# A state-space block and a gated FFN on one core: the residual in pieces, norm scales, sums of squares and low-rank inputs moved

## What was changed

The residual of a batch is added one token block at a time, one block behind each gated output of the last step, instead of all four at once; the statistics of the mid norm then follow behind the fourth. GpSimd computes the scale of the attention norm of batch 0 behind the third gate's weights, and that of the mid norm behind the low parts of y of the last step's third part; VectorE normalises for the FFN behind the first sum of squares of that part. In the last step TensorE does the sums of squares behind the second output product, and the banks go in that order; in its fourth part ScalarE rounds y's high part before the second squares. In the FFN, the weight slice of batch 1's low-rank input (`A`) comes ahead of the last but one w2 slice of batch 0, and ScalarE takes the last w2 of batch 0 before it scales that low-rank input. For the very last tile, the low-rank part of w2 is made before `up` and not behind it. The two last scale vectors are both computed ahead of the last additions.

```diff
--- before.py
+++ after.py
@@ -92,10 +92,10 @@
             every += [("w1", b, o), ("w3", b, o), ("aux", b, o)]
             if (b, o) == (0, 0):
                 every.append(("B2", b, o))
+            if o + 1 == OT and b + 1 < BATCH:
+                every.append(("A", b + 1, 0))
             if o:
                 every.append(("w2", b, o - 1))
-        if b + 1 < BATCH:
-            every.append(("A", b + 1, 0))
         every.append(("w2", b, OT - 1))
     return every
 
@@ -234,7 +234,8 @@
                         slices.insert(1, ("turn", 1, 0))
                     order += slices
                     if c >= 2 and w is not None:
-                        order += [("ssq", w, c - 2), ("out", w, O_AT[c][1])]
+                        last = [("ssq", w, c - 2), ("out", w, O_AT[c][1])]
+                        order += last if t < LAST else last[::-1]
             for b in range(BATCH):
                 order.append(("A", b, 0))
                 for o in range(OT):
@@ -549,6 +550,8 @@
                 if c < 2:
                     for n, s in enumerate(ring):
                         advance(ahead_of(s))
+                        if (t, c, n) == (LAST, 0, 2):
+                            norm_scale(("attn", 0))
                         if (t, c, n) == (LAST, 1, 1):
                             y_low(w, 0, 0)
                         if n == 1 and v is not None:
@@ -568,6 +571,8 @@
                     if w is not None:
                         y_low(w, z, 0)
                         y_low(w, z, 1)
+                        if (t, c) == (LAST, 2):
+                            norm_scale(("mid", 0))
                         rstd(w, c - 2)
 
             pool.wait_ge(s_half, 1)
@@ -580,9 +585,7 @@
                 for c in range(NC):
                     step(t, c)
             step(LAST, 0)
-            norm_scale(("attn", 0))
             step(LAST, 1)
-            norm_scale(("mid", 0))
             step(LAST, 2)
             step(LAST, 3)
             for b in range(BATCH):
@@ -751,15 +754,19 @@
                     second_sizes(t, c, n)
                 if not ring:
                     if a is not None:
-                        for n in (a, z):
-                            squares(w, n, 0)
-                            squares(w, n, 1)
+                        squares(w, a, 0)
+                        squares(w, a, 1)
+                        if t == LAST:
+                            y_high(w, z, 0)
+                            y_high(w, z, 1)
+                        squares(w, z, 0)
+                        squares(w, z, 1)
                     if v is not None and c == 0:
                         keep_b(v)
                     if follows is not None:
                         for q in range(4):
                             clamped(*follows, q)
-                if a is not None:
+                if a is not None and t < LAST:
                     y_high(w, z, 0)
                     y_high(w, z, 1)
                 for k in waiting:
@@ -890,11 +897,12 @@
                 for o in range(OT):
                     if o + 1 < OT:
                         advance(("aux", b, o + 1))
+                    if n_tile[b, o] == BATCH * OT:
+                        advance(("w2", b, o))
                     hidden(b, o)
+                    advance(("w2", b, o))
                     if o + 1 == OT and b + 1 < BATCH:
-                        advance(("A", b + 1, 0))
                         low_high(b + 1)
-                    advance(("w2", b, o))
                     if b == 0 and o == T_MID1:
                         for kt in range(KT):
                             token_high(("mid", 1), kt, xp_bank(("T", 1, kt)))
@@ -1072,6 +1080,7 @@
                         taps(u, ring[0][2])
                     if w is not None:
                         reduced(w, O_AT[c][0])
+                    extra(0)
                     if v is not None:
                         y_half(v, c, 0)
                     if len(ring) > 1:
@@ -1185,15 +1194,14 @@
             def attn_scale(b):
                 normalise(("attn", b), lambda j: acc[:, b, j, :], lambda j: acc[:, b, j, :])
 
-            def residual(b):
-                dve.wait_ge(s_xres[b], 16 * NC)
-                dve.wait_ge(s_xn, NORMS["attn", b])
-                for j in range(NC):
-                    last = dve.tensor_tensor(acc[:, b, j, :], acc[:, b, j, :], x_ch[:, 1 + b, j, :], ALU.add)
-                last.then_inc(s_x1, 1)
+            def residual(b, j):
+                if j == 0:
+                    dve.wait_ge(s_xres[b], 16 * NC)
+                    dve.wait_ge(s_xn, NORMS["attn", b])
+                dve.tensor_tensor(acc[:, b, j, :], acc[:, b, j, :], x_ch[:, 1 + b, j, :], ALU.add).then_inc(s_x1, 1)
 
             def mid_norm(b):
-                dve.wait_ge(s_x1, b + 1)
+                dve.wait_ge(s_x1, NC * (b + 1))
                 stats(("mid", b), lambda j: acc[:, b, j, :])
 
             def mid_out(b):
@@ -1207,16 +1215,16 @@
                     attn_scale(0)
 
             def tail1(n):
-                if n == 0:
-                    residual(0)
-                if n == 1:
+                residual(0, n)
+                if n == 3:
                     mid_norm(0)
-                if n == 3:
-                    mid_out(0)
+
+            def tail2(n):
+                mid_out(0)
 
             step(LAST, 0, tail0)
             step(LAST, 1, tail1)
-            step(LAST, 2)
+            step(LAST, 2, tail2)
             add_out(NU - 1, O_AT[2][1])
             for kt in range(KT):
                 token_low(("mid", 0), kt, xp_bank(("T", 0, kt)))
@@ -1239,12 +1247,15 @@
 
             def hidden(b, o):
                 n = n_tile[b, o]
+                if n == BATCH * OT:
+                    with_low_rank(b, o)
                 dve.wait_ge(f_silu, n)
                 if n > 1:
                     dve.wait_ge(f_lo, n - 1)
                     dve.wait_ge(f_hi, n - 1)
                 dve.tensor_tensor(sg[:, 1, :], xp_bank(("w3", b, o))[:], sg[:, 0, :], ALU.mult).then_inc(f_g, 1)
-                with_low_rank(b, o)
+                if n < BATCH * OT:
+                    with_low_rank(b, o)
                 dve.wait_ge(f_hi, n)
                 flat = lambda t: t[:, n % YB, :, :].rearrange("p a n -> p (a n)")
                 dve.tensor_tensor(flat(yT_l), sg[:, 1, :], flat(yT_h).bitcast(fp32), ALU.subtract).then_inc(f_lo, 1)
@@ -1295,7 +1306,8 @@
                         attn_norm(1)
                     if b == 0 and o == 4:
                         attn_scale(1)
-                        residual(1)
+                        for j in range(NC):
+                            residual(1, j)
                         mid_norm(1)
                     if b == 0 and o == 7:
                         mid_out(1)
@@ -1308,9 +1320,8 @@
             last_part(0)
             last_part(1)
             last_less(0)
-            final_add(1, 0)
             last_less(1)
-            for j in range(1, NC):
+            for j in range(NC):
                 final_add(1, j)
 
         @block.tensor
@@ -1531,8 +1542,11 @@
                         if c + 1 < NC:
                             states(v, c)
                     if w is not None:
-                        sum_squares(w, c - 2)
+                        if t < LAST:
+                            sum_squares(w, c - 2)
                         project_out(w, O_AT[c][1])
+                        if t == LAST:
+                            sum_squares(w, c - 2)
 
             T_BANKS = [3, 5, 6, 7]
 
@@ -1581,6 +1595,8 @@
                 channels(("A", b, 0), b).then_inc(s_use, 1)
 
             def up(b, o):
+                if n_tile[b, o] == BATCH * OT:
+                    low_out(b, o)
                 for n, kind in enumerate(("w1", "w3")):
                     channels((kind, b, o), b, last=False).then_inc(s_use, 1)
                     if n == 0:
@@ -1588,7 +1604,12 @@
                         pe.wait_ge(f_lowl, b + 1)
                     mm = pe.matmul(xp_bank((kind, b, o))[:], wo_h[:, aux_at(b, o), n * P:(n + 1) * P], wo_h[:, LOW(b), :], start=False, stop=True)
                 mm.then_inc(f_up, 1)
+                if n_tile[b, o] < BATCH * OT:
+                    low_out(b, o)
+
+            def low_out(b, o):
                 n = n_tile[b, o]
+                pe.wait_ge(s_lo, n_lo["aux", b, o])
                 if n == 1:
                     pe.wait_ge(s_lo, n_lo["B2", 0, 0])
                     pe.wait_ge(s_acc, n_acc[NU - 1, 2])
```

## What the kernel has to compute

```python
x = x + _layernorm(attn(_layernorm(x)))
x = x + _layernorm(ffn(_layernorm(x)))

# attn
gate, xBC, dt = jnp.split(hidden_states @ in_proj_w.T, [INTER, INTER + CONV_DIM], axis=-1)
xBC = jax.nn.silu(depthwise_conv4(xBC) + conv_b)
x, Bm, Cm = jnp.split(xBC, [INTER, INTER + NG * SS], axis=-1)
y = _ssd(x, Bm, Cm, D, dt, dt_bias)          # chunked selective scan
yg = y * jax.nn.silu(gate)
yg_g = yg.reshape(Bsz, S, NG, GROUP)
rstd = jax.lax.rsqrt(jnp.mean(jnp.square(yg_g), axis=-1, keepdims=True) + EPS)
return ((yg_g * rstd).reshape(Bsz, S, INTER) * norm_w) @ out_proj_w.T

# ffn; _lora_linear(x, w, a, b) = x @ w.T + 2 * (x @ a.T) @ b.T
h1 = _lora_linear(x, w1, lora_A1, lora_B1)
h3 = _lora_linear(x, w3, lora_A3, lora_B3)
return _lora_linear(jax.nn.silu(h1) * h3, w2, lora_A2, lora_B2)
```

## The kernel as it stood

| | |
|---|---|
| time, median of 3 runs | 1889.59 us (1888.58 to 1889.63) |
| profiled execution, its own time | 1888.1 us |
| its span | 1886.3 us |
| PE busy | 1808.1 us, 96% |
| DVE busy | 1377.9 us, 73% |
| ACT busy | 1304.6 us, 69% |
| POOL busy | 789.2 us, 42% |
| share of PE in the chain that ended last | 77% |
| mean granted TensorE clock | 0.99 |

### Its profile

The page is one execution under the profiler, slowest core; times in us unless marked ns, Lnnn a source line. Parts: engine busy times, 40 slices in busy tenths (PEclk is TensorE's granted clock), DMA queues, the critical chain, the costliest instruction groups (busy, mean ns, idle before and its releaser), DMA issues.

```text
span 1886.3 us, 27985 instructions
## 1 busy us (share of the span) xinstructions
PE 1808.1 (96%) x9906; PEld 1466.1 (78%) x9906; DVE 1377.9 (73%) x2141; ACT 1304.6 (69%) x2532; POOL 789.2 (42%) x611
## 2 busy tenths in 40 slices
PE   6878999999999999999999999999999998899998
PEld 5657888888878888787878788888888876678786
DVE  4678877887778778887788787868787877635432
ACT  4878777796868676867788687767877775243343
POOL 2322525353434343444444343434353524446453
PEclk9999999999999999999999999999999999899999
DMA  3336433343334333534352326343533342224252
GB/s 121 136 107 196 124 118 101 123 134 112 94 124 148 107 121 101 170 101 127 101 164 85 125 75 175 93 135 93 167 105 122 105 158 82 69 74 123 77 162 67
DMA packets 134105, 222.68 MB, mean 118 GB/s; under 512 B 11600, under 2 KB 65616, under 8 KB 125520
## 3 DMA queue, kind: packets, MB, share of 16 engines
q1 hardware_dynamic: 133968, 220.91, 37.9%
HBM read 215.62 MB, written 5.24 MB: 117 GB/s over the span
## 4 chain that ended last, share of the span: by engine, by line
PE 77%; ACT 11%; DVE 4%; issue 3%; DMA 2%; POOL 2%; SPq 1%; ACTq 0%; DVEq 0%; POOLq 0%
PE bank L1364 21%; PE bank L1366 20%; PE bank L1365 20%; PE bank L1421 5%; ACT pm L686 5%; PE bank L1431 4%; PE bank L1403 3%; PE bank L1413 3%; DMA raw<-w_stream 2%; ACT sg L716 1%; ACT sw_h L617 1%; ACT L672 1%; POOL yT_l L510 1%; ACT x_ch L667 1%; DVE x_ch L919 1%
## 5 line engine op out<-in xcount | busy, mean ns | idle before, releaser
L473 POOL TENSOR_TENSOR sw_l<-raw,sw_h 128x512 fp32r<-128x512 f32 x334 | 435.7, 1310 | 799.6 <-ACT sw_h L617 799.3
L1364 PE MATMUL bank<-xT_h,sw_h 128*128 128x512 f32 x1336 | 545.2, 408 | 3.2 <-ACT x_ch L795 2.0
L1366 PE MATMUL bank<-xT_l,sw_h 128*128 128x512 f32 x1336 | 523.1, 392 | 0.0
L1365 PE MATMUL bank<-xT_h,sw_l 128*128 128x512 f32 x1336 | 522.6, 391 | 0.0
L919 DVE SCALAR_TENSOR_TENSOR x_ch<-bank,cpar,x_ch 128x511 f32<-128x511 f32 (+2 forms) x384 | 286.8, 748 | 114.1 <-ACT x_ch L667 105.0
L686 ACT ACTIVATE pm<-pm,gs 128x128 f32<-128x128 f32 x1024 | 320.2, 394 | 0.0
L1364 PEld LDWEIGHTS bank<-xT_h,sw_h 128*128 128x128 f32 x1336 | 252.6, 189 | 65.5 <-issue 13.3
L1365 PEld LDWEIGHTS bank<-xT_h,sw_l 128*128 128x128 f32 x1336 | 252.7, 189 | 55.8 <-issue 6.9
L1366 PEld LDWEIGHTS bank<-xT_l,sw_h 128*128 128x128 f32 x1336 | 252.2, 189 | 55.0
L1364 PE MATMUL bank<-wo_h,yT_h 128*128 128x512 f32 x600 | 242.9, 405 | 16.8 <-POOL yT_l L510 12.8
L1366 PE MATMUL bank<-wo_l,yT_h 128*128 128x512 f32 x600 | 235.8, 393 | 0.0
(11 more groups left out here) (119 smaller groups left out, 2551.5 us busy)
## 6 DMA issues: line engine op xcount, KB each, us to landing
raw<-w_stream SPq DMA_DIRECT2D x352, 256.0 KB, 4.9
pm<-css SPq DMA_DIRECT2D x64, 1024.0 KB, 4.9
ebc<-ecs SPq DMA_DIRECT2D x96, 256.0 KB, 4.9
raw<-f_stream SPq DMA_DIRECT2D x91, 256.0 KB, 2.8
acc<-x_in SPq DMA_DIRECT2D x8, 256.0 KB, 4.8
gsd<-acc SPq DMA_DIRECT2D x2, 1024.0 KB, 4.9
gs<-gsd SPq DMA_DIRECT2D x16, 128.0 KB, 4.6
x_ch<-x_in SPq DMA_DIRECT2D x8, 256.0 KB, 5.5
```

Of the source, the lines that this page charges most:

```text
L473: pool.tensor_tensor(sw_l[:, d, :], src, sw_h[:, d, :].bitcast(fp32), ALU.subtract).then_inc(s_lo, 1)
L1364: pe.matmul(to, lh, rh, start=first, stop=False)
L1365: pe.matmul(to, ll, rh, start=False, stop=False)
L1366: return pe.matmul(to, lh, rl, start=False, stop=last)
```

## Timing with the edit

New time over old: 0.9948, so faster.

The changed kernel took 1879.78 us (median of 8 runs, 1874.14 to 1882.7) against 1889.24 us for the kernel before (median of 8, 1885.39 to 1892.8): a ratio of 0.9948, interval 0.9933 to 0.9963. The forecast was 1880.0 us, between 1875.0 and 1885.5.

What follows compares the result with a forecast made beforehand. TensorE was taken to bound the kernel. Attention tail 4.5 + 3 + 2.5 minus 5, between batches 5 minus 1.5, and 1.2 at the end: about 9.5 us less, 1880.0 us, between 1875.0 and 1885.5.

Steps and rivals of the forecast that it cites:

- The wait for y's low part loses about 4.5 us: Last attention unit: with the residual in pieces and an earlier norm scale, about 4.5 of TensorE's 5.5 us wait goes.
- The sums' 3.3 us are mostly hidden: Attention tail: moving the sums of squares behind the output products hides most of TensorE's 3.3 us in two waits.
- 2 to 3 us of half-clock matmuls go: Attention tail: the slow matmuls after the removed waits, an estimated 2 to 3 us, should mostly go.
- Two new bank waits of 1.5 to 2.5 us, some at half clock, 5 us in all: Attention tail: transposes' second bank and first FFN bank wait for output additions, 1.5 to 2.5 us idle each.
- Between the batches 5 us go and 1.5 come back; 1.2 at the end: FFN: sw_l and wo_l waits and slow matmuls go; the late final scale returns 1 to 2 us; last tile's wait goes.
- The rival that the changed order merely trades old waits for new ones of the same size: Nearest forecast: new bank waits outweigh removed ones, final scale stalls batch two, about 1894 us; 0.03 slower, 0.07 within 0.2%.

## Afterwards

### Why the prediction came out right, and where its terms were off

The forecast was about 9.5 us less, 1880.0 us; the medians gave 1889.24 - 1879.78 = 9.5 us. The main cause: about two thirds of the gain is the attention tail, from the first gated product of the last unit to the first hidden product of the FFN, which fell from 65.57 to 57.84 us, 7.7 of 11.3 us in the two profiles. With the FFN moves alone the tail stayed at 65.60 us and the kernel gained 3.6 us by the stretches (2.4 us by the medians). The tail's gain takes two changes together: the residual in pieces, with both norm scales moved on GpSimd, and the new order of the sums of squares. With the residual whole and the scales in their old places, and the rest of the change in place, the tail was 65.70 us; with the sums in their old order, and GpSimd's mid norm scale placed so that it held nobody up, 64.04 us. So the sums alone gain nothing and the pieces alone 1.5 us; together they gain 7.7 us. The reason is that TensorE meets two waits in a row. The pieces and the earlier scale let the last gate follow its SiLU, and TensorE's wait for y's low part falls from 5.5 to 0.7 us; but VectorE's mid norm then lies ahead of the second reduction, and with the old order TensorE stood at the first sum of squares for 3.9 us. The new order lets it do the second output product there.

Part of the 7.7 us is the clock. In the profile of the changed kernel the granted clock of the tail is 1.00 in place of 0.92, and the same matmuls take 56.51 - 52.91 = 3.6 us less. But this is not settled by the program: a kernel that differs only in the FFN's second batch had the same waits in the tail, a clock of 0.97 and matmuls of 54.57 us, and its tail took 59.50 us. So the change gave the tail 6.1 to 7.7 us in the two executions seen.

Point by point:

- *The wait for y's low part loses about 4.5 us.* Right: 5.5 - 0.7 = 4.8 us, with the last gated product at 1630.71 against the forecast 1631.4 (the changed kernel's tail began 0.7 us sooner, so the gate came as far behind its start as forecast). That this is the work of the pieces, and not of the earlier scale for the most part, is not shown: VectorE's scaling of the attention output starts 2.6 us earlier, and no run parts the two.
- *The sums' 3.3 us are mostly hidden.* Right as part of the whole; as a change by itself it is wrong: with the residual whole, the 3.3 us went and 4.2 us of bank waits came.
- *2 to 3 us of half-clock matmuls go.* About right: 3.6 us in one execution, 56.51 - 54.57 = 1.9 us in the other.
- *Two new bank waits of 1.5 to 2.5 us, some at half clock, 5 us in all.* The waits were named and sized rightly, 2.0 us for the transposes' second bank and 2.2 us for the first FFN bank, 4.2 us in all. The half-clock part did not come in the profile of the changed kernel; behind the second wait it came in the other execution. That wait is entirely the place of one addition in VectorE's program: with that addition ahead of the low-rank part the tail fell by another 2.4 us.
- *Between the batches 5 us go and 1.5 come back; 1.2 at the end.* This is the term that was mis-sized on the other side. The waits of 1.1, 2.6 and 1.2 us all went, and with them 1.7 us of matmul time; but 1.8 and 1.1 us came back in front of batch 1's first two down products, 2.9 us. The net was 3.6 us in place of 4.7. The mechanism was the one named: TensorE comes to batch 1 earlier, but GpSimd computes batch 0's final scale only behind the second tile's slices, and VectorE does batch 1's first hidden product behind that scale. With the scale one tile earlier both waits went, and the stretch was 3.5 us shorter.
- The new place of the two last scale vectors, which the forecast left out, shows no gain: outside the listed waits TensorE was idle for 7.4 us of the last stretch before and 7.5 us after.

So the sum was right partly by luck: the tail gave 6.1 to 7.7 us where 5 were forecast (4.5 + 3 + 2.5 - 5), the FFN 3.6 where 4.7 were. The forecast's terms add up to 9.7 us. The profiles' 11.3 us is more than the 9.5 us between the medians; with the tail of 59.50 us it would be 9.7 us. Executions of one kernel lie several microseconds apart, and the interval of the ratio allows 7 to 12.7 us. The FFN moves alone, with the tail as before, fit: 3.6 us by the stretches, and a ratio of 0.9988 (0.9978 to 0.9998), which is 0.4 to 4.2 us.

The rival that the changed order merely trades old waits for new ones of the same size fails for the whole change (1879.78 against 1889.24 us). For the sums by themselves it holds (65.70 against 65.57 us), and for the pieces by themselves it nearly does (64.04 us).

### What to carry to other kernels

When an engine meets several waits in a row, taking one away moves the loss to the next; price the removal of the whole row, and test the halves alone before crediting either. When the bottleneck engine is brought forward to a boundary (the next batch, the first FFN bank), list what the other engines' programs still have in front of the operation that frees its bank there: two such places, one addition and one norm scale, were worth 2.4 and 3.5 us of their stretches here. Where executions scatter more than the effect, cut the span at instructions common to all kernels and compare the stretches.

### What the runs showed of the hardware

**What a short wait does to the clock is not the same in every execution.** In the changed kernel the matmuls behind the 2.19 us wait in front of the first FFN product go on at full clock:

```profile
1662.66 0.50 PE L1375 MATMUL bank<-xT_h,sw_h 128*128 128x512 f32 x1 [2.19 <-DVE acc L1038]
1663.00 0.39 PE L1376 MATMUL bank<-xT_h,sw_l 128*128 128x512 f32 x1
```

In a kernel that only computes batch 0's final scale earlier on GpSimd, and whose program is the same there, the same wait is followed by a few fast matmuls and then by slow ones, 0.43 us apart and not 0.23, which is the lower of the two levels (1.2 and 2.4 GHz):

```profile
1666.51 0.50 PE L1375 MATMUL bank<-xT_h,sw_h 128*128 128x512 f32 x1 [2.19 <-DVE acc L1038]
...
1668.54 0.63 PE L1376 MATMUL bank<-xT_h,sw_l 128*128 128x512 f32 x1
1668.97 0.63 PE L1377 MATMUL bank<-xT_l,sw_h 128*128 128x512 f32 x1
```

That made its tail 59.50 - 57.84 = 1.7 us longer. In the kernel before, waits of 5.46, 1.74 (some 6 us behind the former) and 2.63 us were all followed by slow matmuls; behind a wait of 1.75 us in the changed kernel, in front of batch 1's first down product, the matmuls stayed fast. The Trainium skill (TensorE: Matmul & The Clock Gate, What's actually happening) says that the half clock is the default and that recent activity releases it; the traces agree in the two levels and in the fall behind waits, and show besides that waits of 1.7 to 2.2 us go either way.

**VectorE and GpSimd take turns.** A residual piece takes 0.68 us when GpSimd is idle (1631.32) and 1.79 us when it starts just behind a GpSimd subtraction (1625.88, against 1625.85):

```profile
1625.85 1.29 POOL L474 TENSOR_TENSOR sw_l<-raw,sw_h 128x512 fp32r<-128x512 f32 x1 [1.35 <-ACT sw_h L620]
```

In the kernel before, the four additions in a row took 5.18 us, with GpSimd at work beside them. The Trainium skill (SBUF — State Buffer, SBUF: two separate sides) says that a VectorE operation with two SBUF inputs and a GpSimd operation that reads SBUF hold a shared port pair in turn, each for its whole length. The trace agrees: the GpSimd subtraction ends at 1625.85 + 1.29 = 1627.14, and 1627.14 + 0.68 = 1627.82 is within 0.2 us of the piece's end at 1625.88 + 1.79 = 1627.67. At 0.68 us each, four pieces would take 2.7 us (an estimate); they took 5.18 us in a row and 1.18 + 1.79 + 0.78 + 0.68 = 4.4 us one at a time. So most of the cost of the turns is still paid; what the pieces gain is that they mostly lie in gaps that VectorE has anyway while it waits for the next SiLU.
